# Where the first norm of a block is computed in the first phase of a two-layer network

## What was changed

Norm 0 of block 0 is computed ahead of pass 0. Every pass that is followed by another one with a stage `a1` (the new flag `nxt`, passes 0 to 6) computes norm 0 of block j+1: its statistics behind the scan on VectorE, its square root ahead of the second SiLU of the shared expert on ScalarE, and its rows ahead of the additions to X. TensorE begins a pass with the transposes of norm 0. Pass 7 is written out behind the loop, without the flag.

```diff
@@ -569,12 +569,13 @@
         def stages(eng, body):
 
 
-            body(0, True, False, False)
-            body(1, True, True, False)
-            with eng.Fori(2, NBLK) as j:
-                body(j, True, True, True)
-            body(NBLK, False, True, True)
-            body(NBLK + 1, False, False, True)
+            body(0, True, False, False, True)
+            body(1, True, True, False, True)
+            with eng.Fori(2, NBLK - 1) as j:
+                body(j, True, True, True, True)
+            body(NBLK - 1, True, True, True, False)
+            body(NBLK, False, True, True, False)
+            body(NBLK + 1, False, False, True, False)
 
         def passes(eng, body):
 
@@ -1051,8 +1052,11 @@
                                                 rhs=XFB[:, h, :], start=h == 0, stop=h == KC - 1)
                 last.then_inc(ug_ready.sem, 1)
 
-            def first_layer(j, a1, a2, b):
+            def first_layer(j, a1, a2, b, nxt):
                 j1, j2 = j - 1, j - 2
+                if a1:
+                    pe.wait_ge(o_ready.sem, o_ready.at(j, 0))
+                    turn(j, norm0_ready, xn, 0, turned0)
                 if a2:
                     pe.wait_ge(o_ready.sem, o_ready.at(j1, 1))
                     pe.wait_ge(attn0_added.sem, attn0_added.at(j1, 0))
@@ -1063,9 +1067,6 @@
                 if b:
                     pe.wait_ge(z_added.sem, z_added.at(j2, 0))
                     turn(j2, normb_ready, xnb, 6, turnedb)
-                if a1:
-                    pe.wait_ge(o_ready.sem, o_ready.at(j, 0))
-                    turn(j, norm0_ready, xn, 0, turned0)
                 if a2:
                     pe.wait_ge(squared.sem, squared.at(j1, 2))
                     for h in range(KC):
@@ -1580,17 +1581,15 @@
                 act.wait_ge(ug_ready.sem, ug_ready.at(j, n + 1))
                 act.activation(Hh[:, n, :], PS[:, 7, :], ACT.Silu).then_inc(silu_ready.sem, 1)
 
-            def first_layer(j, a1, a2, b):
+            def first_layer(j, a1, a2, b, nxt):
                 j1, j2 = j - 1, j - 2
                 if b:
                     deviations(j2, statsb_ready, mvb, sdb, stdb_ready)
                 if a1:
-                    deviations(j, stats0_ready, mv, sd, std0_ready)
+                    act.wait_ge(mixed.sem, mixed.at(j, 0))
+                    columns(j, turned0, 0, lambda h: XN[:, h, :, 1:TB + 1], xT0_ready)
                 if b:
                     columns(j2, turnedb, 6, lambda h: XFB[:, h, :].rearrange("p (b t) -> p b t", b=B), xTb_ready)
-                if a1:
-                    act.wait_ge(mixed.sem, mixed.at(j, 0))
-                    columns(j, turned0, 0, lambda h: XN[:, h, :, 1:TB + 1], xT0_ready)
                 if a2:
                     for h in range(KC):
                         act.wait_ge(centred.sem, centred.at(j1, h + 1))
@@ -1613,10 +1612,13 @@
                         act.wait_ge(y_scaled.sem, y_scaled.at(j1, h + 1))
                         act.activation(KV2[:, h, :], T1[:, h, :], ACT.Identity, bias=vec0[:, 6, h:h + 1])\
                             .then_inc(y_ready.sem, 1)
+                if nxt:
+                    deviations(j + 1, stats0_ready, mv, sd, std0_ready)
                 if b:
                     shared_silu(j2, 1)
                     apart(act)
                     act.activation(HN0[:, bass.ds(j2 * NT, NT), :], xnb, ACT.Copy).then_inc(hn_kept.sem, 1)
+            deviations(0, stats0_ready, mv, sd, std0_ready)
             stages(act, first_layer)
 
             act.wait_ge(route_in, 1)
@@ -2137,14 +2139,10 @@
                 dve.tensor_tensor(X[:, j, 2:4, :], X[:, j, 2:4, :],
                                   PS[:, bank + 1, :].rearrange("p (i n) -> p i n", i=2), ALU.add).then_inc(done.sem, 1)
 
-            def first_layer(j, a1, a2, b):
+            def first_layer(j, a1, a2, b, nxt):
                 j1, j2 = j - 1, j - 2
-                if a1:
-                    ln_stats(j, stats, mv, stats0_ready)
                 if b:
                     ln_rows(j2, stdb_ready, sdb, rsb, mvb, xnb, normb_ready)
-                if a1:
-                    ln_rows(j, std0_ready, sd, rs, mv, xn, norm0_ready)
                 if a2:
                     dve.wait_ge(mu_ready.sem, mu_ready.at(j1, 1))
                     for h in range(KC):
@@ -2185,6 +2183,8 @@
                                 data1=KV[:, h, x * TB:(x + 1) * TB], initial=ST[:, h, (x + 1) * TB - 1:(x + 1) * TB],
                                 op0=ALU.mult, op1=ALU.add))
                     steps.after(steps.n)
+                if nxt:
+                    ln_stats(j + 1, stats, mv, stats0_ready)
                 if b:
                     shared_gated(j2, 1)
                 if a1:
@@ -2192,6 +2192,8 @@
                         steps.mark(dve.scalar_tensor_tensor(KV[:, h, :], in0=KV[:, h, :], scalar=vec0[:, 4, h:h + 1],
                                                             in1=ST[:, h, :], op0=ALU.mult, op1=ALU.add))
                     steps.after(steps.n)
+                if nxt:
+                    ln_rows(j + 1, std0_ready, sd, rs, mv, xn, norm0_ready)
                 if a2:
                     dve.wait_ge(attn0_ready.sem, attn0_ready.at(j1, 1))
                     added(j1, 4, attn0_added)
@@ -2206,6 +2208,8 @@
                     added(j2, 6, z_added)
                     dve.wait_ge(z_added.sem, z_added.at(j2, 1))
                 steps.reset()
+            ln_stats(0, stats, mv, stats0_ready)
+            ln_rows(0, std0_ready, sd, rs, mv, xn, norm0_ready)
             stages(dve, first_layer)
             dve.wait_ge(logits_kept.sem, logits_kept.at(NBLK, 0))
             dve.sem_inc(p1_done, 1)
```

## The computation

```python
n = layernorm(x)                                   # "norm 0"
xx = shift_by_one_token(n)
xk, xv, xr = (n * m + xx * (1 - m) for m in (mix_k, mix_v, mix_r))
k, v, r = xk @ Wk.T, xv @ Wv.T, xr @ Wr.T
state_t = k_t * v_t + exp(decay) * state_(t-1)     # scan over the tokens
o = r * (first * k * v + state)
x = x + (layernorm(o) * ln_g + ln_b) @ Wo.T
n = layernorm(x)                                   # "norm b"
scores = n @ Wg.T                                  # router, used by the next phase
u, g = split(n @ Ws1)
x = x + (u * silu(g)) @ Ws2                        # shared expert
...
```

## Where the time went without the edit

| what | value |
|---|---|
| median of 3 runs | 3384.76 us (3372.04 to 3393.47) |
| the profiled execution | 3397.82 us, span 3396.1 us |
| mean granted TensorE clock | 0.858 |
| busy in the span: PE, DVE, ACT, POOL | 2433.1, 1558.2, 1262.3, 326.4 us |
| 170 to 425 us (inside the first phase): PE, DVE, ACT busy | 215.3, 145.8, 64.3 us of 255 |
| granted clock in the three thirds of that stretch | 0.79, 0.84, 0.79 |

### One profiled run, no edit

How to read it: one execution, slowest core, us unless ns; L and a number is a source line. 1 busy time by engine, 2 the same in 40 slices (tenths; PEclk the granted TensorE clock), 3 DMA queues, 4 the chain that set the end, 5 groups by cost and what they waited for, 6 DMA issues and landing times. The chain is left out here.

```text
span 3396.1 us, 55777 instructions
## 1 busy us (share of the span) xinstructions
PE 2433.1 (72%) x19162; PEld 1290.5 (38%) x19163; DVE 1558.2 (46%) x3042; ACT 1262.3 (37%) x2152; POOL 326.4 (10%) x348
## 2 busy tenths in 40 slices
PE   3888814674667687768555768888885698999990
PEld 1445402442334343434233412222223554666650
DVE  3766431222677797767812256556562311111113
ACT  1222201221356566656552434444455211233320
POOL 0000043003011100110001210000000240000006
PEclk7878757997888998989777878888898699999995
DMA  8100012221555533563335542121110041111115
GB/s 238 47 0 0 0 56 88 85 85 58 175 108 127 124 80 79 122 132 83 77 64 187 154 103 57 50 59 50 50 50 1 33 141 56 40 46 44 45 42 147
DMA packets 301593, 270.23 MB, mean 80 GB/s; under 512 B 143584, under 2 KB 273776, under 8 KB 299376
## 3 DMA queue, kind: packets, MB, share of 16 engines
q1 hardware_dynamic: 288752, 233.25, 26.1%
q0 software_dynamic: 12672, 34.62, 3.5%
HBM read 145.44 MB, written 122.19 MB: 79 GB/s over the span
## 5 line engine op out<-in xcount | busy, mean ns | idle before, releaser
L2421 DVE TENSOR_REDUCE R<-PS 128x1 f32<-128x512 f32 x512 | 323.8, 684 | 185.1 <-PE PS L1360 178.0
L1841 ACT ACTIVATE R<-PS 128x1024 f32<-128x1024 f32 x256 | 260.7, 1020 | 255.9 <-PE PS L1375 255.7
L1510 PE MATMUL PS<-EXP,R 128*128 x576 | 274.0, 599 | 0.0
L1360 PE MATMUL PS<-EXP 96*128 96x512 bf16 x512 | 197.3, 428 | 83.1 <-DVE R L2421 55.1
L2555 DVE TENSOR_TENSOR R<-R,PS 128x512 f32<-128x512 f32 x72 | 49.5, 687 | 371.8 <-PE PS L1510 371.8
L1672 ACT ACTIVATE EXP<-PS 32x512 f32<-32x512 f32 x256 | 150.5, 588 | 148.0 <-PE PS L1215 145.5
L1375 PE MATMUL PS<-EXP 97*128 97x512 bf16 x512 | 166.3, 412 | 29.6 <-DMA EXP<-R 27.8
L1663 ACT ACTIVATE EXP<-PS 32x512 f32<-32x512 f32 x256 | 150.2, 587 | 70.0 <-PE PS L1194 67.7
L1215 PE MATMUL PS<-EXP 128*24 128x64 f32 x4096 | 86.5, 245 | 105.1 <-ACT EXP L1663 80.3
L1385 PE MATMUL PS<-R,EXP 128*32 128x512 f32 x1024 | 152.7, 672 | 2.2 <-ACT R L1841 2.2
L1039 PE MATMUL PS<-EXP,WA 128*128 128x512 f32 x320 | 145.3, 603 | 3.9 <-DVE EXP L2157 3.9
(11 more groups left out here) (332 smaller groups left out, 4181.4 us busy)
## 6 DMA issues: line engine op xcount, KB each, us to landing
EXP<-stack SPq DMA_DIRECT2D x384, 64.0 KB, 2.2
stack<-EXP SPq DMA_DIRECT2D x64, 192.0 KB, 2.7
xs<-WA SPq DMA_DIRECT2D x5, 2048.0 KB, 16.0
R<-xs SPq DMA_DIRECT2D x80, 128.0 KB, 2.1
ys<-R SPq DMA_DIRECT2D x80, 128.0 KB, 1.7
xs<-WA SPq DMA_DIRECT2D x4, 2304.0 KB, 17.4
WA<-xs SPq DMA_DIRECT2D x72, 128.0 KB, 2.0
ys<-WA SPq DMA_DIRECT2D x72, 128.0 KB, 1.7
```

Source lines behind the costliest of these rows:

```text
L1360: nc.tensor.matmul(PS[:, s % 2, :], lhsT=q[0:SROWS, 0, hh, qt * P:qt * P + P], rhs=q[0:SROWS, 1, hh, :], start=True, stop=True).then_inc(m ...
L1510: last = nc.tensor.matmul(PS[:, bank, :], lhsT=XST[u][:, h, :], rhs=w[:, bass.ds(e, 1), h, :].rearrange("p e n -> p (e n)"), start=h == 0, ...
L1841: act.activation(PT[kt % 2][:, 2 * hp:2 * hp + 2, :], PS[:, 3 + 2 * hp:5 + 2 * hp, :], ACT.Exp, scale=DH ** -0.5).then_inc(exp_ready.sem, 1)
L2421: dve.tensor_reduce(MXS[n % 2][:, s:s + 1], PS[:, s % 2, :], AX.X, ALU.max)\
```

## On the chip

The edit hardly moved the run time (-0.42%).

The changed kernel takes 3372.34 us (median of 20 runs, 3354.9 to 3389.65) against 3386.2 us before (median of 20). The ratio is 0.9958, with a 95% interval of 0.9938 to 0.9977: faster by 0.4%, about 14 us (the interval is 8 to 21 us). The forecast was 3403 us.

What follows compares the result with a forecast made beforehand. VectorE was taken to bound scan to handover, TensorE's continuous work to follow from the squares. A 5.7 us later o, less the shorter handover, gave net +4 us in five passes, +20 us: 3403 us, range 3384 to 3422 us.

Steps and rivals of the forecast that it cites:

- TensorE's continuous work starts again with the squares: Handover in a steady pass: TensorE resumes once the squares of centred o exist, 10.4 us after o ends.
- Net +4 us for each of the five passes: Passes 2 to 6: o ends 5.7 us later, the handover gets shorter; +20 us in all.
- The end of o: VectorE, scan to handover: statistics, square root, table load, SiLU and rows ahead of o delay its end by 5.7 us.
- The wait behind the SiLU: VectorE stands still for square root (0.3 us), table load (1.28 us) and second SiLU (0.60 us) on ScalarE.
- The handover from o to the squares: End of o to squares: TensorE transposes as soon as o is done, about 8.6 us instead of 10.4.
- Passes outside the five: Passes 0 and 1 about even, with no SiLU to delay; pass 7 and later phases as before.
- The way to the other side that I named: SiLU's stall falls into slack as TensorE's projections set the pace; 1.8 us gained six times, about 3374 us.

Runs made afterwards that it cites:

- the lightly filled kernel before: The kernel before with 8 unread 128x512 matmuls per pass, cut to fit TensorE's idle gaps; 3361.26 us (median of 7), ratio 0.9937.

## Afterwards

### Why the prediction was wrong

**The main cause of the outcome.** The kernel became 14 us faster because TensorE spends less of each pass at half clock. A pass hands over to the next between VectorE's product o, which ends a block's scan stage, and ScalarE's squares of the centred o; behind the squares TensorE computes variance, router, shared expert and projections, up to VectorE's next products KV (k times v). Before, a pass took its own statistics of norm 0 ahead of the rows of norm b, so TensorE stood idle 2.1 to 3.7 us between the mean of o and the transposes, and it ran at half clock for 18 us per handover. With norm 0 computed a pass earlier, that gap is at most 0.9 us and half clock lasts 9 us. The stretch from the squares to the next KV fell from 24.0 to 20.1 us in the mean of passes 3 to 7. At full clock, with idle time filled by matmuls that nobody reads, it takes 18.7 us in both kernels, so what it gained is the clock's. That is 3.9 us against 1.7 us lost between KV and the squares, 2.2 us net a pass.

That this gap matters is shown by a run of its own: putting three unread matmuls into it in the kernel before, and changing nothing else, raised the granted clock from between 0.75 and 0.85 a pass to between 0.96 and 1.00 and gave 3370.0 us, as much as the change. That the change raised the clock by closing this gap, and not by something else that it moved, fits this run and is not shown by itself.

**The step that failed.** I said that TensorE's continuous work starts again with the squares, and then took its length as fixed, so that all that was lost ahead of the squares was lost by the pass: "Net +4 us for each of the five passes". It was not fixed: it fell by 3.9 us. The sum had no term for the clock, although the table of the time before showed 0.79 to 0.84 in this phase. The rows at hand showed 3.19 us for a mean that takes 1.98 us when the clock is full. (The sum itself, 3384.8 and 20 us, gives 3405 us and not 3403 us; that changes nothing.)

**What held.** The end of o was to come 5.7 us later behind KV, by the statistics, the rows and a wait for the SiLU; it came 5.7 us later (17.8 instead of 12.1 us). The wait behind the SiLU was real and on the path: with the square root behind the SiLU instead of ahead of it the changed kernel takes 3353.7 us, 19 us less. A steady pass gains 2.3 us by the wait and 1.1 us by the clock, which rose to between 0.92 and 0.96. The Trainium skill, in "ScalarE: Activation LUTs", "What ACT_TABLE_LOAD costs", puts a table load at about 1283 ns and a drain of about 1380 ns on top of it. The load agrees (1.28 us); the drain is not in this trace, where the load starts when the square root ends (233.75 us) and the SiLU 1.29 us after it.

**What was mis-sized.** The handover from o to the squares was to fall from 10.4 to 8.6 us; it fell from 10.3 to 6.4 us in the mean of five. I had added the mean and both sets of transposes at their half-clock times, and they ran partly at full clock: the transposes of norm b took 1.04 us, not 1.9. At full clock throughout, the handover takes 9.4 us in the kernel before and 5.9 us in the changed one. So at an equal full clock the change costs 2.2 us a pass, where I had 4. Its steady passes are then slower, as forecast, but by about half as much.

**Passes outside the five.** Pass 0 was to come out even. Its DF (the subtraction with which a block's mixing begins) to the next DF went from 27.4 to 30.6 us, as the statistics and rows put ahead of o had nothing to overlap with; pass 1 lost 0.7 us and pass 2 0.2 us. Passes 3 to 6 gained 8.4 us. Pass 7 to the end of the phase was to stay and gained 5.5 us, again mostly the clock (DF to KV of pass 7: 23.3 to 19.5 us). Together that is the 9.7 us by which the first phase is shorter in the profiled executions.

**The way to the other side that I named.** If the SiLU's wait fell into slack, so that only the shorter handovers counted, the kernel was to take about 3374 us. It takes 3372.3 us, and that is luck: the wait cost time in every pass, and what made up for it, the clock, is in neither sum.

**What stays open.** With the norm early but the old order of transposes and copies the steady passes are as long as in the changed kernel (44.3 and 44.6 us), while the medians are 3379.0 and 3372.3 us. The intervals of the two overlap, and I have not shown that the difference is one. Nor is it shown why the gap between mean and transposes, 2.5 us in one handover, holds the clock down where gaps of 1.9 and 2.3 us on either side of the two do not. It is not the idle time in sum: in the changed kernel with the square root behind the SiLU, TensorE stands idle 3.8 us ahead of its first transposes and 2.2 us behind its last ones, 6.1 us in a handover against 6.6 us in one before, and the clock is 0.92 to 0.96.

### What to carry to other kernels

Where TensorE works in bursts with short waits between them, look at the granted clock by stretch before summing durations: a row that was taken at half clock is not a fixed cost, and a change that moves TensorE's idle time can gain or lose more by the clock than by its path. To separate the two, fill the idle time of both kernels with matmuls that nobody reads and compare them at full clock. And a function of another table put into ScalarE's list ahead of one that is wanted soon costs its own wait, the reload and the delay of everything behind it: here VectorE waits 2.3 us in each such pass.

### What the runs showed of the hardware

- TensorE stayed at half clock long after its idle time was over. In the kernel before it was busy without a pause from 250.4 us on, and full clock came back only at about 260 us, some 20 us after it fell. What it had done just before that was a mean, 2.5 us of nothing, transposes and 2.3 us of nothing. The Trainium skill, in "TensorE: Matmul & The Clock Gate", "HAM oscillation — how this bites in real kernels", tells of a kernel in which short bursts of matmuls stand between longer waits for data, and each burst starts at the lower clock again. This trace agrees in kind: the clock falls at each of the five handovers.
- Three added matmuls a pass in the gap between mean and transposes of the kernel before are worth 16 us of 3386, and 13 spread over three gaps 22.5 us. In the changed kernel 22 of them, more than its gaps hold, cost 34 us (3372.3 to 3406.3 us).
- With the clock at 1.00 throughout, a steady pass repeats to 0.02 us (passes 3 to 6 of the lightly filled kernel before: 40.28 to 40.30 us). Without it the same passes of the kernel before take 45.8 to 47.5 us. The scatter of a kernel's executions, some 35 us from lowest to highest, goes along with the clock: of the changed kernel's, one of 3384.2 us shows a mean granted clock of 0.863 and one of 3354.9 us 0.882, and over its 20 runs the correlation of time and clock is -0.78. Which of the two follows the other is not shown.
